# Gated graph: VectorE's first tiles of rows and its first two widenings are interleaved

### Which function is being tuned?

```python
for _ in range(NUM_STEPS):      # 6
    h = jnp.maximum(node_feats @ W1.T + b1, 0.0) @ W2.T + b2
    msg = jax.ops.segment_sum(h[src], dst, num_segments=n_nodes)
    gx = msg @ W_ih.T + b_ih
    gh = node_feats @ W_hh.T + b_hh
    xr, xz, xn = jnp.split(gx, 3, axis=-1)
    hr, hz, hn = jnp.split(gh, 3, axis=-1)
    r = jax.nn.sigmoid(xr + hr)
    z = jax.nn.sigmoid(xz + hz)
    n = jnp.tanh(xn + r * hn)
    node_feats = (1.0 - z) * n + z * node_feats
```

### What does the change do?

Only VectorE's program order at the start of the stage changes. The order was: widen block 0, widen block 1, 20 tiles of rows. It becomes: 10 tiles of rows, widen block 0, 10 tiles of rows, widen block 1. The orders of the other engines, the loads and all waits stay as they were.

```diff
-                    for u in range(2):
-                        widen(u)
-                    rows(0, range(EARLY * HB))
+                    half = EARLY * HB // 2
+                    rows(0, range(half))
+                    widen(0)
+                    rows(0, range(half, EARLY * HB))
+                    widen(1)
                     for n in range(GR):
```

### What does the profiler show before the change?

How to read it: one execution, slowest core, us unless ns; L and a number is a source line. 1 busy time by engine, 2 the same in 40 slices (tenths; PEclk the granted TensorE clock), 3 DMA queues, 4 the chain that set the end, 5 groups by cost and what they waited for, 6 DMA issues and landing times. The chain is left out here.

```text
span 3987.1 us, 60551 instructions
## 1 busy us (share of the span) xinstructions
PE 3644.2 (91%) x18871; PEld 3074.8 (77%) x18871; DVE 2524.6 (63%) x4970; ACT 1513.0 (38%) x3542; POOL 649.6 (16%) x608
## 2 busy tenths in 40 slices
PE   5997879999999999999999799968899999869995
PEld 2554459989889899899898588835788888848885
DVE  7875755565565655655554555554788887577775
ACT  0363211121121211211211544433788887136663
POOL 0000000000000000000000200000666665012221
PEclk9997989999999999999999899979899999879998
DMA  1363112222222222222221211001333332331113
GB/s 42 65 106 87 49 49 78 86 67 85 85 68 86 74 80 89 64 89 84 69 84 54 62 39 29 24 30 40 96 101 101 100 101 78 141 79 37 38 38 118
DMA packets 265362, 288.37 MB, mean 72 GB/s; under 512 B 70603, under 2 KB 237471, under 8 KB 264427
## 3 DMA queue, kind: packets, MB, share of 16 engines
q1 hardware_dynamic: 233845, 208.33, 17.9%
q0 software_dynamic: 24192, 66.15, 5.8%
q10 hardware_dynamic: 7030, 10.16, 0.7%
HBM read 242.09 MB, written 42.48 MB: 71 GB/s over the span
## 5 line engine op out<-in xcount | busy, mean ns | idle before, releaser
L976 PE MATMUL bank<-a_wide,parts 125*128 125x448 f32 x4200 | 873.5, 367 | 0.0
L976 PEld LDWEIGHTS bank<-a_wide,parts 125*128 125x128 f32 x4200 | 785.6, 188 | 79.1 <-issue 9.9
L2210 POOL DMA_INDIRECT rows<-h_dram,src_t x392 | 384.7, 981 | 184.9 <-issue 101.2
L2326 ACT ACTIVATE hot<-eq,ea 128x80 f32<-128x80 f32 x1568 | 405.3, 352 | 0.0
L1026 DVE CAST a_wide<-a_cols 125x2240 fp32r<-125x2240 bf16 x210 | 274.4, 1323 | 157.0 <-PE bank L976 141.8
L951 POOL TENSOR_TENSOR nf_g<-nf,nf_g 128x896 fp32r<-128x896 f32 x42 | 94.5, 2251 | 1528.2 <-ACT nf_g L1114 1528.2
L985 PE MATMUL bank<-nf_g,whh 128*128 128x448 f32 x1512 | 340.0, 369 | 0.0
L985 PE MATMUL bank<-msg,wc 128*128 128x448 f32 x1512 | 339.4, 369 | 0.0
L2252 PEld LDWEIGHTS bank<-prod,hot 128*80 128x80 f32 x2352 | 289.2, 150 | 53.1 <-issue 1.0
L2252 PE MATMUL bank<-prod,hot 128*80 128x128 f32 x2352 | 321.8, 273 | 0.0
L1119 ACT ACTIVATE msg<-bank 128x448 fp32r<-128x448 f32 x84 | 41.1, 542 | 704.6 <-PE bank L976 704.6
(11 more groups left out here) (432 smaller groups left out, 5862.9 us busy)
## 6 DMA issues: line engine op xcount, KB each, us to landing
a_cols<-a_dram SPq DMA_DIRECT2D x210, 546.9 KB
a_dram<-a_cols SPq DMA_DIRECT2D x15, 1250.0 KB, 10.0
w<-in_w SPq DMA_DIRECT2D x4, 2728.0 KB
deg_bc<-deg_dram SPq DMA_DIRECT2D x42, 224.0 KB, 6.1
gate_bc<-gate_dram SPq DMA_DIRECT2D x42, 224.0 KB, 3.2
rows<-h_dram,src_t POOLq DMA_INDIRECT x392, 2.8
w<-y_rows SPq DMA_DIRECT2D x12, 512.0 KB, 12.9
w<-in_w SPq DMA_DIRECT2D x6, 896.0 KB
```

The source lines that it names most:

```text
L976: ins = nc.tensor.matmul(p_msg[f][:, 0:GW], parts[0:SPB, m, c * HB + k, f * 128:(f + 1) * 128], a_wide[u % 2][0:SPB, k, :], start=(c == 0 ...
L2210: nc.gpsimd.indirect_dma_start(out=rows[n % ITC][:, :], out_offset=None, in_=h_dram, in_offset=bass.IndirectOffsetOnAxis(ap=src_t[:, n:n + ...
L2326: ins = nc.scalar.activation(hot[:, q % 2, j, m, :], eq[:, q % 2, j, :], ACT.Copy, scale=ea4[:, q * UC + j, m:m + 1])
```

### How fast was the old version?

| What | Value |
|---|---|
| Median of three runs | 3988.84 us |
| Profiled execution, its own time | 3988.8 us |
| Profiled execution, span | 3987.1 us |
| TensorE matmul busy | 3644.2 us, 91% of the span |
| TensorE weight load busy | 3074.8 us, 77% |
| VectorE busy | 2524.6 us, 63% |
| ScalarE busy | 1513.0 us, 38% |
| Mean granted TensorE clock | 0.958 |
| VectorE widening (L1026) | 210 times, 1323 ns each |

### What did the forecast say?

The prediction took TensorE inside the gated graph as the bound, so an earlier start of the messages by 12 us should reach the end: 3988.84 - 12 = 3977 us, 3971 to 3986 eight times in ten.

### Faster or slower?

About level: a run takes 0.33% less time than it did.

The changed kernel took 3975.68 us (median of 8 runs, 3969.15 to 3979.82) against 3987.20 us (8 runs, 3982.23 to 3992.16). The ratio is 0.9967, with a 95% interval of 0.9957 to 0.9978. The difference of the medians is 11.5 us, and the interval is some 9 to 17 us.

The account below looks back on a forecast made before the run.

Parts of the forecast that it names:

- reaches the end nearly whole: Gated graph from 604 us on: TensorE busy 1567.49 of 1571.00 us, so a gain at its start should reach the end.
- The timetable: Stage start: tile three at 549.7, tile ten 555.6, first block widened by 557.9, messages near 566 instead of 578.05.
- The first 6 us at half clock: Start of the rows: clock 0.50 to 0.53 for 6 us, a tile some 1.6 us, then clock 1.00.
- VectorE's pace: Rows after the first 6 us: VectorE sets the pace at 0.84 us a tile, ten tiles 8.4 us.
- That 12 us: Start of the first messages: near 566 instead of 578.05, 12 us earlier, taken whole off the kernel's time.
- the fifth block: Adjacency load asked for near 568, landing near 576.5, wanted near 578.6, so nothing is lost.
- the late second widening: Behind all rows, until 567.7: hides behind the first block's messages of 4.2 us, but delays loads of later blocks.
- The strongest way to slower: Rows and first three blocks at half clock: rows end 2 us late, blocks cost 12.6 us more, 4003 us; slower 5%.

### Why was the prediction right?

**The main cause of the measured outcome** is that VectorE no longer stands in front of the rows while two transfers land. Before, it waited 11.62 and 3.60 us for the two blocks of adjacency, widened both, and only then drained the two row banks that TensorE had filled long before; TensorE stood still for 11.75 us. Now TensorE stands 1.36 us. From the first rows' matmul to the first messages' matmul it is 21.37 us instead of 33.67, 12.30 less, and the medians differ by 11.5 us (ratio 0.9967, interval 0.9957 to 0.9978). With all rows put in front of both widenings the gain came as well (3975.20 us, where the order of before, timed with it, took 3987.73), so it is the drain in front of the waits that counts.

**The stage passes on what its start gains.** The prediction said that this reaches the end nearly whole, because TensorE is busy for 1567.49 of 1571.00 us from 604 us on. It held as far as can be seen: TensorE's first matmul of the gates, which follows the first group's messages, also comes 12.30 us sooner after the first rows' matmul, and the medians of the whole kernel differ by 11.5 us, with an interval of some 9 to 17.

**The timetable.** The prediction put the tenth tile's drain at 555.6, the end of the first widening at 557.9, ten more tiles behind it at 8.4 us, and so the start of the messages near 566, 12 us earlier than before. Counted from the same first rows' matmul (the kernel before enters the stage 0.81 us later, which is added here), the tenth tile's bias add began at 555.9, the widening ended at 558.5 and the messages began at 565.75. The first 6 us at half clock (0.56 measured over 6.03 us), VectorE's pace (17 operations in 7.20 us, 0.85 us a tile) and the widening of 1.32 us were sized well. Two small misses partly cancel: the widening ended 0.6 us later than forecast, and the stretch behind it took 7.27 us and not 8.4. TensorE had made tiles 11 and 12 ahead of the widening's end, and its matmuls of tile 20 wait only for the drain of tile 18, so eight drains and not ten stand between; VectorE's add of tile 20 began 0.39 us after the first messages' matmul. That 12 us and the 12.30 of the trace lie so close is in part luck, as the same order with one register operation more took 20.77 us for this stretch instead of 21.37.

**Two waits for transfers vanish, and no new one comes.** The prediction argued that the fifth block, whose load waits for the late second widening, still lands in time. It held, though the second widening ended at 568.7 (counted in the same way) and not at 567.7. The fifth widening waited 2.75 us for TensorE and none for its transfer. With both widenings put behind all rows, a later place still, no widening waited for a transfer either.

**How much of it is the clock.** The prediction didn't split its 12 us. With the old order and TensorE kept busy by 24 extra matmuls in the idle stretch, the stretch to the messages took 30.96 us. VectorE's wait was as before, and TensorE took up the rows 15.5 us after its first matmul in both. So 2.7 us of the old 33.67 were owed to the clock falling while TensorE stood, and 9.6 us of the gain are the wait alone. The Trainium skill, page "TensorE: Matmul & The Clock Gate", section "HAM oscillation — how this bites in real kernels", says that a wait for a transfer between bursts of matmuls lets the clock fall, so that the next burst starts at the low one. The trace of before agrees: the clock was at 1.00 from 548.4 us, fell to 0.50 at 551.8, inside the 11.75 us of idle time, and had a mean of 0.53 over the first 6 us of the rows behind it.

**Whose wait it was.** With only the second widening moved behind the rows, the stretch took 28.52 us and TensorE stood 6.83 us, until the first block had landed and was widened. That is 5.15 us of the 12.30; the other 7.15 are owed to the first widening's place: 5.47 us of idle time (6.83 against 1.36) and 1.68 us of running time (21.69 against 20.01 us busy), as more of the rows ran at the low clock.

**What of the change is not needed.** With all 20 tiles first and both widenings behind them the kernel took 3975.20 us, against 3975.27 us for the interleaved order; both carried one register operation more per adjacency tile, ahead of the stage. The traces show a loss of 3.4 us to the first gate matmul (49.55 against 46.11 us), of which 0.8 us is the clock at the start, where the orders are the same, and 2.6 us the order: TensorE stood 2.75 us instead of 1.36, and the messages behind took 1.25 us longer. The times don't resolve it. The gain comes from draining rows first; the ten and ten is a refinement of at most the size of the scatter.

**The strongest way to slower** was the clock staying at one half through the rows and the first messages, for 4003 us. It didn't come about: the clock was full within 6 us of TensorE's first matmul and stayed so through the 1.36 us break.

**What stays open.** In the profiled executions the rest of the stage was 1.67 us shorter after the change, and the work behind it 3.72 us. They lie within the scatter of one kernel's runs, and the first is not tied to VectorE's order (from the first group's gates to the last group's 1565.22 us with the old order and TensorE kept busy, 1565.96 with the new order and one register operation more per adjacency tile). What sets them no run here says.

### What carries over to other kernels?

Where an engine serves two streams in program order, put first the work whose inputs are ready, and behind it the work that waits for a transfer: the first instruction in the queue holds back everything behind it. Look for this at the start of a stage, where loads have just been issued, and read the price there: a hole of 11.75 us in 4000 hides in a TensorE that is 91% busy. Count a long TensorE hole at more than its length, as part of the work behind it may run at half clock: so it was here behind holes of 11.75, 6.83 and 2.75 us, but not behind one of 1.36.

### What did the runs show of the hardware that was not expected?

A widening can take more than twice its time when GpSimd works beside it. With both widenings behind the rows, the first one began at 566.42 and the second at 567.66, while GpSimd subtracted from 566.97 to 569.69. The lines of that kernel's trace, and then those of the changed kernel, where the third widening met the end of the subtraction:

```profile
566.97 2.72 POOL L953 TENSOR_TENSOR nf_g<-nf,nf_g 128x896 fp32r<-128x896 f32 x1 [34.18 <-ACT nf_g L1116]
```

```profile
567.66 3.21 DVE L1028 CAST a_wide<-a_cols 125x2240 fp32r<-125x2240 bf16 x1
```

```profile
567.13 2.76 POOL L951 TENSOR_TENSOR nf_g<-nf,nf_g 128x896 fp32r<-128x896 f32 x1 [35.76 <-ACT nf_g L1116]
...
569.48 1.59 DVE L1026 CAST a_wide<-a_cols 125x2240 fp32r<-125x2240 bf16 x1 [1.58 <-PE bank L976]
```

The second widening took 3.21 us where the median of the 210 is 1.32, and ended at 570.87, 1.18 us after GpSimd did. In the changed kernel the widening began 2.35 us into the subtraction, took 1.59 us, and also ended 1.18 us after it. So the widening's end goes with the end of the subtraction and not with its own start: it looks as if it had stood until GpSimd was through. The other way round, the subtraction took 2.72 and 2.76 us in these two traces, where a widening was running when it began, and 2.12 us in the kernel before, where none was (its longest of 42 is 2.26). Spans on GpSimd are rough in the profile. The Trainium skill, page "Trainium Architecture — The Big Picture", section "What this means for kernel authors", calls the port pair that the two engines share an exclusive lock, "not a bandwidth split". These traces agree with that. It cost nothing here, since the first block's messages were still running.

In the same kernel TensorE stood 2.75 us ahead of the messages; the clock fell to 0.50 at 567.5, inside that break, and its mean over the next 3.61 us of work was 0.58. In the changed kernel a break of 1.36 us left it at 1.00. So the longer break cost 1.25 us in the messages behind it (13.84 against 12.59 us for three blocks) on top of its own length. Each of the two is one trace.
